# A new table of places for every instance of a stage, and no unread matmuls

## The diff under test

Every instance of a stage gets a new place, and `WARM` becomes empty: 99 unread matmuls at 54 instances go. No other line is changed. The diff, with the table cut to its first part, the stages around the quantised layer and the last line:

```diff
 PLACE = {
-    "x0_norm": [1, 2, 4, 6, 7, 9, 15, 25], "x0_z": [3, 5, 8, 13, 14, 16, 27, 31],
-    "x0_t": [10, 12, 18, 19, 20, 24, 29, 32], "x0_gate": [11, 17, 21, 22, 23, 26, 33, 34],
-    "x0_split": [28, 30, 39, 43, 47, 55, 62, 68], "x0_forget": [35], "router": [36],
-    "x0_stack": [37, 38, 44, 50, 59, 64, 72, 79], "x0_score": [40, 41, 46, 56, 63, 70, 78, 88],
-    "x0_value": [42, 48, 51, 61, 69, 76, 84, 89], "x0_back": [45, 52, 60, 67, 73, 82, 86, 91],
-    "x0_group": [49, 57, 66, 71, 81, 90, 92, 95], "split0": [53, 74, 87, 97, 98, 99, 102, 104],
...
-    "w8_scale": [120, 131, 146], "w8_units": [133, 138, 168], "w8_whole": [136, 165, 182],
-    "x1_norm": [143, 152, 159, 163, 183, 185, 187, 188], "x1_z": [153, 157, 161, 178, 190, 194, 195, 199],
-    "w8_back": [156, 170, 186], "x1_t": [164, 171, 172, 189, 197, 202, 204, 207],
-    "x1_out": [177, 179, 193, 196, 198, 205, 206, 212], "f1_z": [180, 192, 203, 208, 209, 216, 224, 225],
-    "split_out": [184, 201, 222, 233, 234, 235, 244, 258], "f1_t": [191, 210, 211, 215, 217, 221, 226, 227],
-    "split2": [200, 213, 218, 219, 228, 231, 236, 271], "w8": [214, 223, 230], "scale_rows": [220],
-    "f1_scale": [229], "f1_up": [232, 237, 238, 239, 240, 241], "f1_gate": [242], "f1_prod": [243], "f1_out": [245],
-    "f1_down": [246, 247, 249, 250, 254, 257, 261, 267], "x2_z": [248, 251, 252, 255, 263, 264, 272, 276],
-    "x2_t": [253, 259, 260, 265, 270, 274, 279, 282], "a_kv": [256, 262, 268, 269, 278, 280, 288, 311],
...
-    "f3_back": [656, 661],
+    "x0_norm": [1, 2, 3, 5, 8, 11, 12, 18], "x0_z": [4, 6, 7, 10, 14, 20, 22, 29],
+    "x0_t": [9, 13, 15, 16, 17, 21, 23, 32], "x0_gate": [19, 24, 25, 26, 28, 30, 33, 34],
+    "x0_split": [27, 31, 39, 42, 46, 50, 63, 67], "x0_forget": [35], "split0": [36, 54, 76, 91, 95, 97, 99, 102],
+    "x0_stack": [37, 38, 43, 49, 56, 65, 70, 78], "x0_score": [40, 41, 48, 55, 62, 68, 77, 84],
+    "x0_value": [44, 45, 52, 57, 69, 72, 83, 89], "x0_back": [47, 53, 60, 66, 74, 82, 86, 93],
+    "x0_group": [51, 59, 64, 71, 81, 87, 94, 96], "f0_z": [58, 73, 75, 80, 90, 92, 100, 105],
...
+    "f0_down": [113, 115, 120, 123, 124, 129, 132, 134, 140, 146, 148, 159, 164, 170, 175, 180],
+    "w8_scale": [126, 137, 144], "w8_units": [136, 154, 169], "x1_norm": [138, 150, 153, 156, 181, 182, 183, 185],
+    "x1_z": [149, 157, 160, 167, 186, 187, 191, 199], "w8_whole": [158, 163, 217],
+    "x1_t": [161, 166, 189, 190, 197, 202, 209, 211], "w8_back": [171, 174, 223],
+    "split2": [172, 213, 232, 238, 243, 316, 419, 487], "x1_out": [177, 178, 193, 195, 200, 203, 214, 219],
+    "f1_z": [179, 188, 198, 205, 208, 210, 221, 226], "f1_t": [184, 206, 212, 215, 216, 218, 222, 227],
+    "router": [192], "w8": [194, 204, 224], "split_out": [196, 201, 207, 220, 231, 235, 240, 246],
+    "scale_rows": [225], "f1_scale": [228], "f1_up": [229, 230, 233, 234, 236, 237], "f1_gate": [239],
+    "f1_prod": [241], "f1_out": [242], "f1_down": [244, 247, 248, 250, 253, 257, 261, 283],
+    "x2_z": [245, 249, 251, 258, 259, 265, 281, 294], "x2_t": [252, 254, 262, 264, 267, 268, 286, 299],
+    "a_kv": [255, 256, 269, 270, 271, 276, 291, 310], "a_stack": [260, 263, 273, 277, 278, 287, 298, 323],
+    "a_max": [266, 274, 279, 289, 295, 308, 317, 328], "a_again": [272, 280, 290, 300, 305, 319, 327, 336],
...
+    "f3_back": [660, 661],
 }
...
 WARM = {
-    ("x0_stack", 0): 1, ("x0_stack", 5): 5, ("x0_stack", 6): 2, ("x0_score", 0): 1, ("x0_score", 1): 1,
-    ("x0_score", 2): 1, ("x0_score", 3): 2, ("x0_score", 4): 1, ("x0_score", 5): 2, ("x0_score", 6): 1,
-    ("x0_score", 7): 1, ("x0_back", 0): 1, ("x0_back", 4): 1, ("x0_back", 5): 1, ("f0_t", 0): 2, ("f0_t", 1): 2,
-    ("f0_t", 3): 2, ("f0_t", 7): 1, ("f0_count", 0): 1, ("w8", 2): 6, ("x1_t", 3): 1, ("x1_t", 4): 4,
-    ("x1_t", 5): 2, ("x1_t", 6): 1, ("x1_t", 7): 2, ("x1_out", 1): 3, ("x1_out", 2): 2, ("f1_t", 0): 2,
-    ("f1_t", 5): 1, ("f1_t", 6): 1, ("f1_t", 7): 4, ("f1_gate", 0): 5, ("f1_prod", 0): 1, ("f1_out", 0): 4,
-    ("a_max", 3): 1, ("a_wt", 0): 1, ("a_kv", 6): 1, ("a_wo", 5): 1, ("b_kv", 7): 1, ("b_stack", 7): 1,
-    ("b_again", 5): 2, ("b_again", 7): 5, ("b_exp", 6): 1, ("b_av", 5): 1, ("b_f", 3): 2, ("f2_route", 0): 1,
-    ("f2_t", 4): 2, ("c_max", 1): 1, ("c_exp", 1): 2, ("c_wo", 2): 1, ("c_wo", 6): 1, ("f3_route", 1): 2,
-    ("f3_gt", 1): 1, ("f3_gate", 1): 3,
+
 }
```

More of the change, by code:

```diff
@@ L86 @@
 PLACE = {
[19 rows of a table removed]
[L106 to L115, removed]
@@ L116 @@
-    "b_norm": [401, 414, 422, 433, 449, 461, 478, 480], "b_ft": [411, 419, 436, 441, 456, 467, 484, 490],
-    "b_f": [413, 423, 439, 443, 462, 476, 487, 498], "b_last": [418, 435, 444, 445, 470, 489, 491, 502],
[7 rows of a table removed]
-    "c_stack": [541, 548, 561, 570, 583, 595, 601, 610], "c_max": [543, 552, 568, 574, 589, 600, 607, 616],
-    "c_again": [551, 562, 575, 585, 598, 609, 617, 627], "c_exp": [556, 565, 581, 591, 605, 611, 621, 633],
-    "c_av": [567, 572, 588, 597, 614, 619, 629, 637], "c_back": [573, 579, 593, 613, 620, 624, 634, 642],
@@ L128 @@
-    "c_wt": [586, 599, 604, 618, 628, 631, 639, 646], "c_wo": [592, 603, 608, 623, 630, 635, 644, 648],
-    "f3_z": [594, 612, 622, 626, 640, 641, 649, 652], "f3_t": [606, 615, 625, 632, 645, 650, 653, 654],
-    "f3_route": [636, 655], "f3_up": [638, 657], "f3_gt": [643, 658], "f3_gate": [647, 659], "f3_down": [651, 660],
-    "f3_back": [656, 661],
[16 rows of a table added]
+    "router": [192], "w8": [194, 204, 224], "split_out": [196, 201, 207, 220, 231, 235, 240, 246],
[3 rows of a table added]
+    "a_kv": [255, 256, 269, 270, 271, 276, 291, 310], "a_stack": [260, 263, 273, 277, 278, 287, 298, 323],
@@ new lines @@
+    "a_max": [266, 274, 279, 289, 295, 308, 317, 328], "a_again": [272, 280, 290, 300, 305, 319, 327, 336],
+    "a_exp": [275, 285, 293, 304, 312, 325, 338, 350], "a_av": [282, 292, 301, 313, 333, 340, 353, 362],
+    "b_kv": [284, 296, 309, 320, 334, 342, 360, 367], "a_back": [288, 302, 311, 324, 343, 346, 363, 372],
+    "a_wt": [297, 306, 318, 329, 349, 359, 371, 377], "a_wo": [303, 315, 326, 337, 354, 368, 375, 385],
+    "a_norm": [307, 322, 330, 341, 365, 376, 378, 393], "b_qt": [314, 331, 344, 348, 370, 388, 392, 401],
@@ new lines @@
+    "b_q": [321, 335, 347, 355, 379, 391, 398, 406], "b_stack": [332, 345, 352, 361, 389, 396, 404, 413],
+    "b_max": [339, 351, 358, 366, 395, 403, 409, 420], "b_again": [356, 357, 384, 400, 412, 421, 422, 438],
+    "b_exp": [364, 373, 394, 407, 417, 427, 442, 448], "b_av": [369, 381, 399, 416, 423, 439, 450, 453],
+    "b_back": [374, 382, 408, 418, 429, 444, 457, 459], "b_wt": [380, 386, 411, 424, 433, 449, 469, 472],
+    "b_wo": [383, 390, 414, 428, 441, 455, 471, 476], "b_norm": [387, 397, 425, 431, 451, 468, 478, 483],
@@ new lines @@
+    "b_ft": [402, 415, 432, 437, 458, 474, 482, 490], "b_f": [405, 426, 436, 443, 462, 480, 486, 494],
[7 rows of a table added]
+    "c_stack": [538, 545, 562, 570, 583, 589, 596, 610], "c_max": [541, 550, 567, 580, 590, 600, 606, 615],
+    "c_again": [553, 560, 573, 588, 599, 607, 616, 625], "c_exp": [555, 564, 578, 593, 604, 613, 622, 633],
+    "c_av": [565, 571, 585, 605, 608, 617, 629, 640], "c_back": [569, 594, 595, 611, 618, 626, 635, 642],
+    "c_wt": [582, 597, 603, 614, 624, 632, 639, 647], "c_wo": [587, 602, 609, 623, 630, 636, 646, 649],
@@ L132 @@
+    "f3_z": [598, 612, 620, 628, 634, 638, 650, 651], "f3_t": [619, 621, 627, 631, 644, 645, 653, 654],
+    "f3_route": [637, 655], "f3_up": [641, 656], "f3_gt": [643, 657], "f3_gate": [648, 658], "f3_down": [652, 659],
+    "f3_back": [660, 661],
 }
```

## What the kernel has to compute

```python
x = x + tanh(g_xattn[0]) * L0_xattn(layernorm(x), ctx)   # 8 heads, gated (mLSTM-like) scores, group norm
x = x + tanh(g_ffn[0])   * L0_ffn(layernorm(x))          # 8 experts, top 2, capacity 320, GELU * gate
x = x + tanh(g_xattn[1]) * L1_xattn(layernorm(x), ctx)   # x @ W1.T + mean(ctx) @ W2.T + b
x = x + tanh(g_ffn[1])   * L1_ffn(layernorm(x))          # quantised MLP, four maxima over the whole tensor
x = x + tanh(g_xattn[2]) * L2_xattn(layernorm(x), ctx)   # causal self-attention, cross-attention, 16 heads, MLP
x = x + tanh(g_ffn[2])   * L2_ffn(layernorm(x))          # 8 experts, top 2, SiLU * up
x = x + tanh(g_xattn[3]) * L3_xattn(layernorm(x), ctx)   # cross-attention, 16 heads
x = x + tanh(g_ffn[3])   * L3_ffn(layernorm(x))          # 8 experts, top 2, plus a shared MLP
return x
```

## The kernel as it stood

| what | value |
|---|---|
| time, median of 3 runs | 472.33 us (471.04 to 473.14) |
| the profiled execution: its span | 469.7 us |
| TensorE matmuls busy | 396.9 us (85%), 4210 |
| VectorE busy | 374.7 us (80%), 1061 |
| ScalarE busy | 312.6 us (67%), 662 |
| GpSimd busy | 232.8 us (50%), 324 |
| the chain that ended last | TensorE 49%, VectorE 27%, ScalarE 11%, issue 6%, GpSimd 4% |

### One profiled run, no edit

How to read it: one execution, slowest core, us unless ns; L and a number is a source line. 1 busy time by engine, 2 the same in 40 slices (tenths; PEclk the granted TensorE clock), 3 DMA queues, 4 the chain that set the end, 5 groups by cost and what they waited for, 6 DMA issues and landing times.

```text
span 469.7 us, 11462 instructions
## 1 busy us (share of the span) xinstructions
PE 396.9 (85%) x4210; PEld 256.1 (55%) x4210; DVE 374.7 (80%) x1061; ACT 312.6 (67%) x662; POOL 232.8 (50%) x324
## 2 busy tenths in 40 slices
PE   2778768699999886119999999899999999999995
PEld 1655444456576542008566666665665667667442
DVE  7547988986989978889867887988898869877842
ACT  2358778565654376444989878867558558999660
POOL 5415888846657689606345611234765746211100
PEclk9999996899999999558999999999999999999999
DMA  6860000460000000000000000000000000000001
GB/s 181 267 51 19 1 2 0 163 180 2 2 1 1 1 1 1 0 0 2 1 3 1 3 2 1 3 1 3 1 1 2 1 1 3 2 3 3 1 0 47
DMA packets 26004, 11.30 MB, mean 24 GB/s; under 512 B 16359, under 2 KB 22877, under 8 KB 25949
## 3 DMA queue, kind: packets, MB, share of 16 engines
q1 hardware_dynamic: 25948, 10.56, 8.7%
HBM read 10.03 MB, written 0.52 MB: 22 GB/s over the span
## 4 chain that ended last, share of the span: by engine, by line
PE 49%; DVE 27%; ACT 11%; issue 6%; POOL 4%; DMA 1%; SPq 1%; DVEq 0%; ACTq 0%
PE psum L728 15%; PE psum L914 6%; POOL work L665 3%; ACT phase L1288 3%; PE psum L899 3%; PE psum L901 3%; PE psum L900 3%; PE psum L1004 2%; PE psum L735 2%; DVE work L1610 2%; ACT phase L1119 2%; DVE qs L1722 2%; PE psum L1046 2%; DVE at L1622 2%; DVE stats L1329 2%
## 5 line engine op out<-in xcount | busy, mean ns | idle before, releaser
L586 POOL TENSOR_TENSOR rstd<-mv,mhalf 128x1 f32<-128x1 f32 x88 | 48.3, 554 | 103.7 <-DVE mv L1331 103.5
L665 POOL TENSOR_TENSOR work<-work 128x512 f16<-128x512 f32 x64 | 74.4, 1185 | 41.1 <-ACT work L1180 41.1
L1722 DVE TENSOR_REDUCE qs<-psum 128x4 f16<-128x512 f32 x96 | 59.6, 690 | 7.9 <-PE psum L1004 7.7
L1119 ACT ACTIVATE phase<-psum 128x1024 f16<-128x1024 f16 (+2 forms) x60 | 50.7, 866 | 8.7 <-PE psum L728 5.3
L1180 ACT ACTIVATE work<-work 128x512 f16<-128x512 f32 x64 | 37.7, 628 | 24.3 <-DVE work L1610 17.8
L1233 ACT ACTIVATE work<-psum 128x512 f32<-128x512 f32 x64 | 37.2, 595 | 23.2 <-PE psum L901 20.3
L1288 ACT ACTIVATE phase<-psum 128x512 f32<-128x512 f32 x96 | 49.6, 612 | 1.7 <-PE psum L728 1.6
L914 PE MATMUL psum<-wout,work 128*128 128x128 f16 x768 | 48.8, 222 | 0.9 <-POOL work L665 0.6
L899 PE MATMUL psum<-zTh,split 128*128 128x512 f16 x128 | 49.3, 385 | 0.1
L914 PEld LDWEIGHTS psum<-wout,work 128*128 128x128 f16 x768 | 45.6, 99 | 6.7 <-POOL work L665 2.6
L900 PE MATMUL psum<-zTl,split 128*128 128x512 f16 x128 | 49.3, 385 | 0.0
(11 more groups left out here) (333 smaller groups left out, 947.1 us busy)
## 6 DMA issues: line engine op xcount, KB each, us to landing
stage_f<-in_L_ffn_W_in SPq DMA_DIRECT2D x1, 2048.0 KB, 9.9
stage_f<-in_L_ffn_w SPq DMA_DIRECT2D x1, 2048.0 KB, 10.3
x<-in_x SPq DMA_DIRECT2D x1, 512.0 KB, 4.3
c<-in_ctx SPq DMA_DIRECT2D x1, 512.0 KB, 5.5
w<-in_L_ffn_W SPq DMA_DIRECT2D x2, 256.0 KB
out<-x SPq DMA_DIRECT2D x8, 64.0 KB, 1.6
phase<-in_L_ffn_w_up SPq DMA_DIRECT2D x1, 192.0 KB
phase<-in_L_ffn_w_gate SPq DMA_DIRECT2D x1, 192.0 KB
```

Of the source, the lines that this page charges most:

```text
L586: ch.do(pool.tensor_tensor(rstd[:, col:col + 1], mv[:, col, 1:2], mhalf[:, 0:1], ALU.pow), sem("rstd_ready"))
L665: ch.do(pool.tensor_tensor(hidl[:, n % 2, k, :], act[:, n % 2, k, :], hidh[:, n % 2, k, :], ALU.subtract), sem("hid_low"))
L1119: ch.do(A(out, view(u), ACT.Copy), banks.freed(stage, b, name))
L1722: ch.do(v.tensor_reduce(groups(qs[:, b, :, 3 * DA:3 * DA + 1], 4)[:, j], u, AX.X, ALU.max, negate=True), free_of(stage, b, f"s{j}"))
```

## Expected

The prediction took the kernel as one chain through eight layers, with no engine bounding it throughout. It summed 472.3 - 2 + 4 + 1.8 - 1 = 475 us, with a range of 464 to 486.

## Timing with the edit

The edit cost 1.6% of the run time.

The kernel became slower: 480.38 us (478.58 to 481.68, 4 runs) against 471.75 us (471.04 to 473.14, 4 runs), a ratio of 1.0165 with an interval of 1.0131 to 1.0199, or +8.6 us. A second set gave 482.32 us against 473.69 us, 1.0187 (1.0146 to 1.0228). The profiled execution has a span of 479.3 us, with a mean granted clock of 0.909 where the kernel before had 0.955. Of the 661 instances 554 have a new number in the table; 107 keep theirs.

What follows compares the result with a forecast made beforehand.

Steps and rivals of the forecast that it cites:

- 22 us of TensorE's time freed, 2 us of them a gain: Removing 99 unread matmuls frees about 22 us of TensorE; 2 us gained around 150 to 176 us and at the tail.
- The first layer falls to the half clock, +4 us: Without unread matmuls, much of the first layer runs at the half clock, costing about 4 us of latency on the chain.
- The quarter of the read work: Of some 15 us read work over 30 to 70 us, a quarter is latency on the chain: about 4 us.
- The quantised layer's matmuls restart at the half clock, +1.8 us: Matmuls after 171 us start at the half level; about half of a 3.7 us restart is lost: 1.8 us.
- The removal in sum, -2 + 4 + 1.8 = +3.8 us: Terms for removing 99 unread matmuls: 2 us gained, 4 us lost in the first layer, 1.8 us lost after 171 us.
- The new order keeps the shape of the old one: -1 us, give or take 6: The new order for all stages keeps the old shape; its effect was taken as -1 us, give or take 6.
- The forecast's other side: VectorE and ScalarE queues hide the slower clock, TensorE waits at 180 to 210 us partly close: 465 us; faster by over 0.5%: 0.36.

## Looking back

### Why the prediction was wrong

The direction was right and the size wrong: +2.7 us were forecast (475 us), +8.6 us measured (480.38 against 471.75 us).

**The main cause.** The change loses TensorE's granted clock where the chain of work runs through TensorE, and the new order loses more of it than the old one. Taking the unread matmuls out of the old order alone costs 0.95% (0.52 to 1.37), about 4.5 us. The rest, 0.7 to 0.9% or 3.3 to 4.4 us, comes with the new order, and giving only its last part, the last attention and the last layer, back to the old order brings 3.0 us (482.32 to 479.29 us on one chip). The time from the last attention output to the end goes with the clock that was granted in it, whichever order it has: in eight profiles 27.9 and 28.6 us at 0.97, 29.4 us twice at 0.93, 30.4 us at 0.90, 31.8 us at 0.87, and 35.1 and 35.2 us at 0.79 and 0.80. The largest single piece of the loss there is the down projections of the last layer, sixteen matmuls with little beside them. Their second half took 3.70 us in the three profiles with unread matmuls near it and 5.19 to 6.42 us in the five without: this loss goes with the removal. Their first half took 3.70 us in the three profiles with the old order of the end and 5.08 to 6.41 us in four of the five with the new one, one of them with all unread matmuls put back: this loss goes with the order. With seven unread matmuls put back near the end both took 3.70 us in the profile, but the kernel as a whole was not faster for it (480.94 us); in that profile the clock fell in the attentions instead, to 0.74 to 0.84 in windows of 5 us.

**"22 us of TensorE's time freed, 2 us of them a gain."** The first half is right and the gain didn't come: in the old order without them no stretch became shorter by more than 0.7 us. In particular the end was counted among the places that would gain; it lost 1.5 us in the old order and 3.9 and 7.2 us in the new one. The sign of this term was wrong: the unread matmuls in the last layer were few, and I read few as unimportant, where the kernel before has a clock of 1.00 over 23.4 us in which TensorE is busy for 21.6 us.

**"The first layer falls to the half clock, +4 us."** The clock did fall there, to 0.67 to 0.83 in the four windows of 10 us from 50 to 90 us, but against the kernel before no cost can be seen: up to the first down projection of the experts that kernel took 90.4 us, the old order without unread matmuls 89.9 us, and five profiles of the new opening 86.4 to 91.5 us. That does not mean that the other engines hide the slower clock. The same instructions of the new opening, from VectorE's first update of `x` on, took 48.3 us at a granted clock of 0.68 and 44.8 us at 0.81; between them lie 3.4 us, nearly the size of the forecast term. VectorE is busy for 85% of the slower of the two stretches, ScalarE for 75%, GpSimd for 80%. The quarter of the read work that the sum put on the chain was read from no row.

**"The quantised layer's matmuls restart at the half clock, +1.8 us."** Right: in the old order without unread matmuls the 24 matmuls took 12.41 instead of 10.54 us, and the stretch from the maximum over the layer's input to the maximum behind its first two products 16.7 instead of 15.0 us.

**"The removal in sum, -2 + 4 + 1.8 = +3.8 us."** Measured alone about +4.5 us. That the sum was nearly right is luck, since two of its three terms were not: the largest cost was put in the first layer, and by the one profile of that kernel the loss lay in the experts and the attention behind them (1.5 us), in the quantised layer (1.7 us) and at the end (1.5 us).

**"The new order keeps the shape of the old one: -1 us, give or take 6."** This is the step that failed, by 4 to 5 us: the new order cost 3.3 to 4.4 us, and the forecast gave no reason for its -1. Its shape was not the same where it mattered. At the end it lets the clock fall earlier, as above. In the quantised layer it defers the splitting of the third feed-forward layer's weights, so that GpSimd reaches its preparation of rows and masks 4 us earlier and works beside VectorE's four passes that quantise the input, which took 6.21 us in all instead of 2.05 us. Holding GpSimd back until they were done brought them to 1.83 us, but the stretch up to the products' maximum only from 18.3 to 17.3 us, because the 24 matmuls behind them then took 13.07 us instead of 12.51 us, at a lower clock; the kernel as a whole was not faster for it (482.85 us).

The Trainium skill states in "SBUF — State Buffer", section "Who interferes with whom", that such a pass can take a port pair that VectorE shares with GpSimd, and that the one that comes second blocks for the whole instruction. This case's trace agrees: the passes take 1.20 to 2.40 us beside GpSimd's clearing and masking, each ending just after an instruction of GpSimd, and 0.43 to 0.49 us alone. Beside GpSimd's multiplications of rows in the kernel before they took only 0.47 to 0.61 us, and there GpSimd was the slower one: its three multiplications took 2.47 us instead of 1.77 us in the kernel after.

**The forecast's other side.** 465 us would have needed the order to close the waits of TensorE between 180 and 210 us. The stretch of the quantised layer from the products' maximum to the first down matmul is 28.1 or 28.2 us in the eight profiles taken, with VectorE busy for 24.3 us of it: it is a chain of maxima and roundings that neither the table nor the unread matmuls touch.

**What the clock does not explain.** With all 99 unread matmuls put back into the new table the mean granted clock rises from 0.909 to 0.937, and the kernel becomes slower still, 485.39 us. At the same mean clock of 0.938 one execution of the kernel before took 476.46 us and one of this kernel 487.16 us. Nine of the unread matmuls now stand ahead of the broadcast of the input's maximum, and VectorE waits 2.83 us for it, where it had waited 0.58 us before the change and 0.89 us in it. The larger part, 6.8 us over the kernel before, lies in the attentions and experts behind the quantised layer and was not taken apart.

**Left open.** Why the new order of the end lets the clock fall where the old one, with nearly the same matmuls, kept it half a layer longer, was not taken apart; the clock also scatters between executions, and most programs have one profile. The remaining 1 to 2 us of the new order before the last block are within the intervals. The stretch of the first experts and the attention behind them grew by 2.3 us in the change and by 1.5 us in the old order without unread matmuls. This goes with a clock of 0.61 and 0.72 from 150 us to its end; in the new order with all unread matmuls, at a clock of 0.99 over the stretch, it took 78.4 us instead of 79.8 us (77.5 us before). It was not tested alone.

### What to carry to other kernels

Matmuls that keep a clock up belong to one order of the work: take them out, or move the work, and each one has to be judged again by whether the chain runs through TensorE there. Their worth is read not from how many there are in a stretch but from what the read matmuls behind them cost at half the clock with nothing beside them, and here that was at the end of the program and behind a global maximum. A new order changes what off-chain engines run beside the chain, so the neighbours of the chain's short passes are to be read as well as the chain.

### What the runs showed that I had not expected

The clock fell at other places in other executions of the same program: the end of the change took 35.1 us in one profile and 31.8 us in another, and ten executions of the old table without unread matmuls ran from 475.18 us (mean clock 0.924) to 482.09 us (0.911). The unread matmuls don't prevent it: thirteen executions of the kernel before ran from 471.11 us (0.955) to 476.61 us (0.944).

A VectorE pass over 128x512 floats took 0.43 us with GpSimd idle and 2.40 us with GpSimd clearing and masking tiles beside it, while 0.47 to 0.61 us were enough beside the shorter GpSimd multiplications of the kernel before.

A full clock is not worth any price: nine unread matmuls and three transposes in front of one broadcast took 4.1 us of TensorE (167.11 to 171.23 us) and VectorE waited 2.83 us for that broadcast, 1.94 us more than in the change.
